# Moving four products of a selective scan between VectorE and GpSimd

**Profiler page.** One profiled execution on the slowest core, in us unless ns is written; L12 is line 12 of the kernel. 1 busy time (PEld: TensorE's weight loads), 2 busy tenths in 40 slices (PEclk: granted clock), 3 DMA queues, 4 the chain that ended last, 5 costly groups with the idle time before them and its releaser, 6 DMA issues.

```text
span 14615.4 us, 165742 instructions
## 1 busy us (share of the span) xinstructions
PE 12610.1 (86%) x28138; PEld 4998.9 (34%) x28138; DVE 13651.7 (93%) x11708; ACT 9675.4 (66%) x18491; POOL 13315.8 (91%) x6041
## 2 busy tenths in 40 slices
PE   5888888888898888888888888898888889898887
PEld 2333333333333333333333333333333333333332
DVE  6999999999999999999999999999999999999995
ACT  5666666666666666666666666666666666666664
POOL 5999999999999999999999999999999999999995
PEclk8999999999999999999999999999999999999999
DMA  3343443434444344443444434344343444434442
GB/s 106 108 128 114 115 124 109 131 107 116 125 113 126 108 116 123 115 126 108 120 120 115 124 108 127 115 114 123 110 131 107 115 125 113 126 109 116 123 114 87
DMA packets 1258943, 1701.97 MB, mean 116 GB/s; under 512 B 402604, under 2 KB 551540, under 8 KB 1257652
## 3 DMA queue, kind: packets, MB, share of 16 engines
q1 hardware_dynamic: 1252644, 1686.94, 39.8%
q10 hardware_dynamic: 5104, 2.89, 0.1%
HBM read 1525.80 MB, written 124.13 MB: 113 GB/s over the span
## 4 chain that ended last, share of the span: by engine, by line
PE 33%; issue 20%; DVE 20%; POOL 17%; DMA 4%; ACT 4%; DVEq 1%; SPq 1%; POOLq 1%; ACTq 0%
PE y_ps L1211 19%; POOL hc L712 13%; DVE h L1371 10%; DVE u_in L1355 7%; PE proj_ps L1152 3%; DMA c_sb<-bc_dram 3%; POOL u_in L686 2%; PE b_ps L1268 2%; PE side_ps L1223 2%; DVE vmax L1334 1%; PE y_ps L1208 1%; ACT a_ps L902 1%; PE side_ps L1197 1%; POOL dtx L670 1%; DMA z<-x_dram 1%
## 5 line engine op out<-in xcount | busy, mean ns | idle before, releaser
L712 POOL TENSOR_TENSOR hc<-h,c_sb 128x1024 f32<-128x1024 f32 x4096 | 9596.9, 2359 | 908.3 <-DVE h L1371 720.6
L1371 DVE TENSOR_TENSOR_SCAN h<-a_ps,carry,u_in 128x512 f32<-128x512 f32 x7168 | 8755.1, 1264 | 297.8 <-ACT a_ps L902 147.1
L1211 PE MATMUL y_ps<-hc,ident 128*128 128x512 f32 x16400 | 8094.8, 619 | 621.4 <-POOL hc L712 559.8
L902 ACT ACTIVATE a_ps<-dt,a_neg 128x512 f32<-128x512 f32 x8192 | 5570.3, 687 | 4268.4 <-DVE h L1371 4229.2
L1211 PEld LDWEIGHTS y_ps<-hc,ident 128*128 128x128 f32 x16400 | 3117.2, 196 | 4341.0 <-issue 3119.5
L1355 DVE TENSOR_TENSOR u_in<-dtx,b_ps 128x1024 f32<-128x1024 f32 x2816 | 3367.1, 1196 | 96.6 <-PE b_ps L1268 89.8
L686 POOL TENSOR_TENSOR u_in<-dtx,b_sb 128x1024 f32<-128x1024 f32 x1282 | 3028.1, 2362 | 0.1
L1268 PE MATMUL b_ps<-b_parts,select 96*128 96x512 bf16 x2816 | 1106.0, 393 | 1108.6 <-DVE u_in L1355 1106.8
L1371 DVE TENSOR_TENSOR_SCAN h<-a_ps,u_in 128x512 f32<-128x512 f32 x1024 | 1200.0, 1208 | 210.0 <-POOL hc L712 98.2
L1268 PEld LDWEIGHTS b_ps<-b_parts,select 96*128 96x128 bf16 x2816 | 281.5, 100 | 2587.4 <-DVE u_in L1355 2020.0
L1152 PE MATMUL proj_ps<-u_ln,w_x 128*128 128x512 f32 x2064 | 972.8, 593 | 4.6 <-ACT u_ln L854 3.7
(11 more groups left out here) (129 smaller groups left out, 7461.5 us busy)
## 6 DMA issues: line engine op xcount, KB each, us to landing
c_sb<-bc_dram SPq DMA_DIRECT2D x4100, 256.0 KB, 3.2
b_sb<-bc_dram SPq DMA_DIRECT2D x1284, 256.0 KB, 3.2
z<-x_dram SPq DMA_DIRECT2D x68, 512.0 KB, 7.5
x_dram<-vmax SPq DMA_DIRECT2D x66, 512.0 KB, 4.6
raw<-x SPq DMA_DIRECT2D x65, 512.0 KB
x_dram<-x SPq DMA_DIRECT2D x129, 256.0 KB, 3.8
out<-raw SPq DMA_DIRECT2D x256, 128.0 KB
x<-x_dram SPq DMA_DIRECT2D x128, 224.0 KB, 7.6
```

The lines of the kernel that those rows point to most:

```text
L712: pool.tensor_tensor(hc[:, ring_at(c * S + s, HC_RING)], h[:, ring_at(c * S + s, H_RING)], c_sb[:, s // C_GROUP % C_RING, s % C_GROUP:s % ...
L902: act.activation(a_ps[:, a_slot(c * S + s, half)], dt[:, c % 2, half], ACT.Exp, scale=a_neg[:, at:at + 1]).then_inc(a_made, 1)
L1211: mm = pe.matmul(y_ps[:, half], ident[:, :], hc[:, ring_at((c * S + s) % (NC * S), HC_RING), half], start=False, stop=(s == S - 1), skip_g ...
L1371: dve.tensor_tensor_scan(h[:, r, half], a_ps[:, a_slot(c * S + s, half)], u_in[:, s % U_RING, half], start, ALU.mult, ALU.add).then_inc(h_ ...
```

**Timings so far.**

| | us |
|---|---|
| median of 3 runs | 14634.12 (14628.88 to 14644.34) |
| the profiled execution | 14617.36, span 14615.4 |
| VectorE busy | 13651.7 (93%), 11708 instructions |
| GpSimd busy | 13315.8 (91%), 6041 instructions |
| TensorE busy | 12610.1 (86%), 28138 matmuls |
| ScalarE busy | 9675.4 (66%), 18491 instructions |

**Reference program.**

```python
x = x + dilation_3x3(_gn(x))
x = x + mamba(_gn(x))          # below
x = x + conv3x3(_gn(x))
x = x + conv3x3(_gn(x))

def step(h, inputs):           # once per token, h is (batch, 256, 32)
    dt_t, x_t, B_t, C_t = inputs
    h = h * jnp.exp(dt_t[..., None] * A) + (dt_t * x_t)[..., None] * B_t[:, None, :]
    y = jnp.einsum('bds,bs->bd', h, C_t)
    return (h, y)
```

**Change tried.** The list of the states whose input GpSimd makes is another one of the same length. States 0 and 2 leave it, states 4 and 22 join it. `DVE_U` is the rest; `load_b`, the `select` table and both `make_u` follow the lists. With 0 in `DVE_U`, VectorE makes the input of an image's first state at the head of the loop over images, and `U_AHEAD`, the number of inputs that GpSimd makes ahead of the loop, goes from 2 to 0.

```diff
 U_RING = 4
 B_RING = 2
-POOL_U = [0, 2, 6, 9, 11, 14, 17, 19, 24, 27]
+POOL_U = [4, 6, 9, 11, 14, 17, 19, 22, 24, 27]
 DVE_U = [s for s in range(S) if s not in POOL_U]
 ND, NP = len(DVE_U), len(POOL_U)
 U_AHEAD = sum(s < U_RING for s in POOL_U)
```

**Outcome.** New time over old: 0.9855, so faster.

The kernel after takes 14422.35 us (14418.28 to 14424.98), the kernel before 14637.52 us in the same comparison: ratio 0.9855, 95% interval 0.9843 to 0.9867, so 1.45% faster or 215 us. The forecast was 14560 us with a range of 14430 to 14690; the direction came true, the size was nearly three times what was forecast.

The account below looks back on a forecast made before the run. The prediction took the loop as bound by VectorE and GpSimd together; window sums gave 0.8 us a chunk, about 110 us over 128 chunks, of which it counted 0.5%, some 75 us: 14560 us, range 14430 to 14690.

Parts of the forecast that it names:

- bound by VectorE and GpSimd together: Loop of 128 chunks: VectorE busy 93% and GpSimd 91% of the span, coupled through three h buffers.
- GpSimd is the longer one at the end of the chunk: From about state 20 to state 1 of the next chunk: GpSimd busy 41.94 of 42.20 us, VectorE only 36.65.
- chunks with a dilation are bound by VectorE's total: Four extra reductions on VectorE mid-chunk; its total binds and stays, so little gain was given to these chunks.
- 0.8 us a chunk: Gain from taking each window's busier engine as its time, 213.3 us against 215.0; about 110 us over 128 chunks.
- four windows: Two chunks cut at about states 20 and 1; predicted times 65.7, 39.1, 63.8 and 44.7 us, together 213.3.
- the second and fourth window: About state 20 to state 1 of the next chunk: GpSimd loses two products (4.7 us), VectorE gains two (2.4 us).
- VectorE's waits for hc: VectorE's waits for GpSimd's products, 98.2 us among scans without carry; named with GpSimd's 720.6 us as the gain's source.
- the windows from state 2 to 20 become bound by GpSimd: First and third windows: strongest way to slower, 0.8 us more a chunk giving 14735 us; chance of slower 0.25.

**Why it became 1.45% faster, and where the forecast of 0.5% went wrong.**

The main cause: GpSimd came to the end of every chunk of 512 tokens late. In the last nine of a chunk's 32 states it had, besides its hc product (scan result times the row of C) for every state, two softplus sums, two dtx products and three products of its own for scan inputs, two of these at states 28 and 30, for states 0 and 2 of the next chunk. At state 31 its hc product began 4.8 us after VectorE's scan was over. With only three h buffers this stopped VectorE, the engine with the most work: its scans of states 0 and 2 in the next chunk waited for a buffer, and its gate, the product that reads the finished sum, waited for TensorE to add up the late hc. These waits at states 0 to 2 came to 10.99 us an image in the four chunks with a dilation and 7.19 us in the last three without. The change takes the two products away from states 28 and 30; the delay at state 31 falls to 0.1 us and the waits to 0.00. With the products for states 0 and 2 cut down to 8 of 512 columns on GpSimd, and VectorE's work left as it was, the kernel took 14477.9 us instead of 14628.6. With two products cut down in the same way in the middle of the chunk, those for states 14 and 19, it took 14627.5: the same 4.7 us of GpSimd work, no gain.

Step by step:

- The forecast took the kernel as bound by VectorE and GpSimd together, coupled through three h buffers. Right. VectorE's busy time stayed (13651.7 and 13646.2 us) and only its idle time fell.
- It said that GpSimd is the longer one at the end of the chunk and VectorE in the rest. Right in direction: moving one product alone already gave most of the gain, 14453.9 us with that of state 2 given to VectorE against that of state 4, and 14439.3 us with 0 against 22.
- It said that chunks with a dilation are bound by VectorE's total, which stays, and gave them little. This is the step that failed. The total was 110 us but those chunks took 112.9 to 116.5 us on average, so VectorE was waiting in them. They fell by 2.8 us each, which makes 11.1 of the 12.0 us saved an image, or 177 us over the 64 of them. The total of an engine bounds a chunk only if the engine never waits. GpSimd's spare time in such a chunk lies mostly at states 10 to 20, behind the dilation, where it has caught up (0.1 us behind) and idles; it can't be kept for states 23 to 31. The forecast cut only two chunks without a dilation into windows and none with one.
- It worked out 0.8 us a chunk by taking, in four windows over two chunks without a dilation, the busier engine of each window as its time: 213.3 us against 215.0. That sum does not hold, for two reasons. The 215.0 us are the windows' lengths with their idle time; the busier engines before the change add up to 65.93 + 41.94 + 60.73 + 44.37 = 213.0 us, so that like compared with like the sum showed no gain. And the product for state 4, made at state 0, falls into the second and fourth window and not into the others; put there, the sum becomes 209.3 us, 1.8 us a chunk, as an estimate. Measured, chunks 5 to 7 of an image fell by 0.3 us each. In these both engines have 103 us of work, and what goes at states 0 to 2 (7.19 us an image) comes back in good part at states 23 to 31 (5.20 to 10.44 us), which a sum of busy times can't show. That the forecast had the direction right owes something to luck: its figure came from this sum, while the gain came from the chunks to which it gave little.
- It said that the gain must come from VectorE's waits for hc, and counted 98.2 us of them. It did come from there, but partly under other names. Of the 10.99 us at states 0 to 2 of the chunks with a dilation, 4.70 stand under hc, 3.59 under TensorE's sum at the gate and 2.66 under ScalarE's decay, and all three go to nothing. Over the whole span the drop stands under the decay (236.8 to 144.1 us) and the gate's sum (106.0 to 4.5 us), and only 17 us of it under hc, since in the last three chunks the waits for hc grow from 4.0 to 8.0 us an image. At the two scans read out of the trace a decay ended within 0.2 us of the hc product that really freed the buffer.
- It said that the time gets longer if the windows from state 2 to 20 become bound by GpSimd. This came in part and was outweighed. GpSimd's added product at state 18 leaves it 3.5 us behind at state 24 instead of 3.0 in chunks with a dilation, where it has time to spare; in chunks 5 and 6 it is 3.6 us behind at state 22 instead of 1.4, and chunk 5 became longer, 109.07 us against 108.44.

What is not settled: cutting GpSimd's two products gave 151 us, the change 215 us. In the cut kernel the gate waits 117.6 us for TensorE, in the changed one 4.5 us, since VectorE spends the time on two products that it has given up elsewhere and comes to the gate at 8.1 us after the chunk's first scan, in the cut kernel at 7.1. That this is the rest is argued from the traces and not shown. The test of it, the gate one state later, failed as a test: it cost 262 us in the kernel before and 177 us in the cut one, since TensorE can't begin the next chunk's sum, nor the rows behind it in its program, until the gate has read the last one.

Contention between the two engines can be left out as a cause. The Trainium skill, "SBUF — State Buffer", section "Who interferes with whom", states that VectorE and GpSimd share a pair of SBUF ports, and that a VectorE instruction with two SBUF inputs contends with a GpSimd one that reads SBUF, while one with a single SBUF input outside the two-port modes does not. Here VectorE's products read `b_ps` and its scans `a_ps` from PSUM, and only one full tile from SBUF. The trace agrees: a product took 1196 ns before and 1195 after on VectorE, 2362 and 2365 on GpSimd, and in the kernel before the 2525 VectorE products that ran beside GpSimd work for over 95% of their time took 1196 ns on average, the 46 that ran beside it for under 10% 1207 ns. On the misread step, the Trainium skill, "Perfetto Trace Analysis", section "Optimization Strategy", says that one should look for the gaps on the engine being optimized within the timestamps of the regime of interest; the chunks with a dilation were such a regime, with 2.7 us of gaps at states 0 to 2 on average (10.99 us over four chunks).

**What to carry to other kernels.**

When two engines feed each other through a few buffers, what counts is how far one is behind the other at each point, not its share of the span: follow the delay from step to step, and take work from where the delay is built up. Here removing 525 us of GpSimd work where it had time to spare gained nothing, and moving a single product of 2.3 us a chunk away from the end of the chunk was worth 175 to 189 us. Before calling a stage bound by an engine, subtract its busy time in the stage from the stage's length; what is left is the most that there is to gain. Compare such sums of busy time with the same sum of the kernel before, not with its length. And a wait named for one engine may be another's: compare when each of the awaited instructions ended.

**What was unexpected.**

A gate of 1.2 us placed one state later cost 262 us, 2.0 us a chunk: until it has read the PSUM tile of the sum, TensorE stands behind it in program order (338.9 us, 2.6 us a chunk), its clock falls behind that wait (0.66 of full speed over the next 3 us where it was read), and 3.5 us after the gate's end VectorE stands behind TensorE (456.6 us of waits for `b_ps` instead of 89.8). Moving an instruction out of its own wait can put a longer one on its neighbours.
